# Order of the value products, transposes and projections within an attention head's slot

**Profile.** One profiled execution on the slowest core, in us unless ns is written; L12 is line 12 of the kernel. 1 busy time (PEld: TensorE's weight loads), 2 busy tenths in 40 slices (PEclk: granted clock), 3 DMA queues, 4 the chain that ended last, 5 costly groups with the idle time before them and its releaser, 6 DMA issues.

```text
span 3686.4 us, 62199 instructions
## 1 busy us (share of the span) xinstructions
PE 3597.9 (98%) x21300; PEld 2972.5 (81%) x21300; DVE 2655.5 (72%) x6298; ACT 2539.4 (69%) x5277; POOL 2241.1 (61%) x2312
## 2 busy tenths in 40 slices
PE   7999999999999999999999999999999998999998
PEld 6888888888888888887888888888888886788887
DVE  7888888888888888866555555555555554888886
ACT  6888989888889888864444444444444443888887
POOL 7777788778778787733333433334334333877874
PEclk9999999999999999999999999999999998999999
DMA  2112110010000100111000000000000001111111
GB/s 67 58 57 64 65 55 22 27 35 27 28 28 27 35 25 23 38 64 39 28 21 21 21 21 21 21 21 21 21 20 21 21 12 53 44 55 47 61 55 35
DMA packets 144175, 131.43 MB, mean 36 GB/s; under 512 B 6416, under 2 KB 142736, under 8 KB 143888
## 3 DMA queue, kind: packets, MB, share of 16 engines
q1 hardware_dynamic: 143888, 127.56, 10.8%
HBM read 93.99 MB, written 33.55 MB: 35 GB/s over the span
## 4 chain that ended last, share of the span: by engine, by line
PE 78%; ACT 10%; DVE 9%; issue 2%; POOL 1%; DMA 0%; POOLq 0%; DVEq 0%; ACTq 0%
PE L_front_ps L1708 13%; PE L_hp_ps L1779 9%; PE L_scores_ps L1708 9%; PE L_oT_ps L1008 9%; PE L_pT_ps L991 9%; PE L_scores_ps L971 7%; PE L_scores_ps L908 6%; ACT L_probs L670 6%; PE L_scores_ps L937 5%; PE L_ha_ps L1795 5%; PE L_scores_ps L921 4%; ACT L_pT L685 3%; DVE L_pT L809 2%; DVE L_probs L787 1%; DVE L_stats L405 1%
## 5 line engine op out<-in xcount | busy, mean ns | idle before, releaser
L566 POOL TENSOR_SCALAR L_probs<-L_probs,L_row_recip 128x512 f32<-128x512 f32 x1024 | 700.1, 700 | 271.0 <-DVE L_row_recip L796 266.7
L1473 POOL TENSOR_TENSOR L_a<-L_a_full,L_a 128x512 fp32r<-128x512 f32 x256 | 338.6, 1323 | 800.4 <-ACT L_a_full L1523 800.3
L670 ACT ACTIVATE L_probs<-L_probs,L_row_shift 128x512 f32<-128x512 f32 x1024 | 736.7, 720 | 111.8 <-DVE L_row_shift L787 108.9
L809 DVE TENSOR_TENSOR L_pT<-L_pT_ps,L_pT 128x512 fp32r<-128x512 f32 x1024 | 678.4, 683 | 66.2 <-ACT L_pT L685 55.3
L685 ACT ACTIVATE L_pT<-L_pT_ps 128x512 fp32r<-128x512 f32 x1024 | 582.2, 599 | 131.9 <-PE L_pT_ps L991 125.8
L787 DVE CUSTOM_DVE_ANT_0 L_probs<-L_scores_ps,L_mask 128x512 f32<-128x512 f32 x1024 | 651.0, 685 | 22.4 <-PE L_scores_ps L971 22.4
L1521 ACT ACTIVATE L_a<-L_a_full 128x512 fp32r<-128x512 f32 x256 | 161.9, 632 | 689.3 <-DVE L_a_full L1653 689.1
L1008 PE MATMUL L_oT_ps<-L_pT,L_v_sb 128*128 128x512 f32 x2048 | 602.9, 416 | 5.0 <-ACT L_oT_part L655 5.0
L991 PE MATMUL L_pT_ps<-ident,L_probs 128*128 128x128 f32 x4096 | 546.8, 276 | 9.0 <-POOL L_probs L566 6.9
L991 PEld LDWEIGHTS L_pT_ps<-ident,L_probs 128*128 128x128 f32 x4096 | 452.5, 141 | 107.7 <-issue 72.4
L971 PE MATMUL L_scores_ps<-L_kT,L_qT 64*128 64x512 f32 x3072 | 430.0, 409 | 9.7 <-DVE L_normed_x L755 5.8
(11 more groups left out here) (150 smaller groups left out, 5986.4 us busy)
## 6 DMA issues: line engine op xcount, KB each, us to landing
L_x_sb<-x SPq DMA_DIRECT2D x64, 512.0 KB, 4.0
res<-x SPq DMA_DIRECT2D x64, 512.0 KB, 3.8
x<-res SPq DMA_DIRECT2D x48, 512.0 KB, 3.5
L_adj_sb<-adj SPq DMA_DIRECT2D x48, 256.0 KB, 2.9
out<-res SPq DMA_DIRECT2D x16, 512.0 KB, 3.9
L_adj_sb<-adj_t SPq DMA_DIRECT2D x16, 256.0 KB, 4.2
L_first_stage<-L_qkv SPq DMA_DIRECT2D x2, 768.0 KB, 7.1
L_later_stage<-L_qkv SPq DMA_DIRECT2D x8, 192.0 KB, 2.5
```

The source lines that it names most:

```text
L566: nc.gpsimd.tensor_scalar(part, part, row_recip[:, h % 4, q:q + 1], 1.0, ALU.mult, ALU.mult,).then_inc(probs_ready, 1)
L670: nc.scalar.activation(part, part, ACT.Exp, bias=row_shift[:, h % 4, q:q + 1], scale=-1.0, accum_out=row_sum[:, h % 4, q:q + 1],).then_inc ...
L809: nc.vector.tensor_tensor(pT[LO][:, i % RING], pT_ps[:, i % BANKS], exact(pT[HI][:, i % RING]), ALU.subtract).then_inc(pT_lo, 1)
L1473: nc.gpsimd.tensor_tensor(a_sb[LO][:, t], a_full[:, t], exact(a_sb[HI][:, t]), ALU.subtract).then_inc(tanh_lo, 1)
```

**Starting point.**

- measured: 3693.05 us (median of 3)
- profiled execution: own time, span: 3688.29 us, 3686.4 us
- TensorE busy: 3597.9 us (98%)
- weight loads: 2972.5 us (81%)
- VectorE, ScalarE, GpSimd busy: 2655.5 us (72%), 2539.4 us (69%), 2241.1 us (61%)
- chain that ended last: TensorE 78%, ScalarE 10%, VectorE 9%, issue 2%, GpSimd 1%
- granted TensorE clock, mean: 0.994

**Computes.**

```
h = maximum(layernorm(x), 0)
q, k, v = split_heads(h @ Wq), split_heads(h @ Wk), split_heads(h @ Wv)
sim = where(adj, q @ k.T * HEAD ** -0.5, -big)        # 512 x 512 per head
out = softmax(sim) @ v
x = x + merge_heads(out) @ Wo + bo
```

**Patch.** TensorE's order within a slot changes. The projections follow the first two transposes directly; then come all eight value matmuls of head `h - 1` (four tiles, high and low part each); the last two transposes of head `h` end the slot. The orders of all other engines, the buffers and the waits attached to each step stay.

```diff
                 transpose(h, 0)
                 transpose(h, 1)
-                times_values(h - 1, 0)
-                times_values(h - 1, 1)
                 chunk("k", 0)
                 chunk("q", 1)
                 chunk("v", 0)
                 chunk("x0", 1)
                 chunk("x1", 1)
+                for t in range(RT):
+                    times_values(h - 1, t)
                 transpose(h, 2)
                 transpose(h, 3)
-                times_values(h - 1, 2)
-                times_values(h - 1, 3)
```

**Predicted.** The prediction took TensorE to set the time, with 78% of the chain. It took 26 us off and put 36 us on, net 10 us slower: 3702 us, between 3668 and 3738 us.

**After the run.** Change in run time: +1.1%.

| | before | after |
|---|---|---|
| measured, median | 3693.05 us (3692.92 to 3693.14) | 3732.3 us (3731.24 to 3734.98) |
| ratio, 95% interval | | 1.0108 (1.0096 to 1.0121) |
| span of the profiled execution | 3686.4 us | 3729.4 us |
| granted TensorE clock, mean | 0.994 | 0.993 |

The change costs 39 us. The mean granted clock (0.994 and 0.993) and the number of instructions (62199) are all but the same, so the time went into waits. The two profiled executions lie 43 us apart, because that of the kernel before was 4.8 us faster than its median and that of the changed kernel 1.1 us.

The account below looks back on a forecast made before the run.

Parts of the forecast that it names:

- The cushion before the first projection: TensorE's spare microsecond before the first projection writes the first scores' bank; predicted gone, arriving 3.3 us after the transposes start.
- the charge of 36 us: Slots where VectorE or ScalarE lags: the lag passes straight to TensorE, 0.14 us per head over 256 heads.
- The gain on TensorE: Eight value matmuls in one run: about 1.84 us instead of two times 1.01; 0.1 us per head, 26 us off.
- The 1.01 us it started from: Time four value matmuls were taken to hold TensorE, from start to start, before the change.
- The wait of the value products for the copies of the head before: Value matmuls on TensorE waiting for the previous head's copies; claimed to go, with no size given.

**Why the prediction was right in direction and short in size.**

**The main cause.** The last four value matmuls of a head used to run on TensorE between the last two transposes and the next scores. In that time ScalarE copied the transposed tiles out and VectorE subtracted the copies from PSUM (the remainders). With the four matmuls moved ahead, the scores follow the transposes directly, and VectorE is still at the remainders when they land. Its program order puts the masks behind the remainders, so in the second slot after an output projection the first mask starts 1.50 us after the scores instead of 0.99 (medians over all slots: 1.50 and 1.31). Moving these four matmuls alone made the kernel 33.3 us slower (3724.95 against 3691.65 us in the same runs); the whole change costs 39. Leaving only two matmuls behind the transposes in the changed order brought it back to 3694.75 us (against 3692.58 in the same runs), with the mask 1.03 us after the scores.

**Why half a microsecond counts.** In much of a batch VectorE and ScalarE are the slower side: in the chain before, a pair of heads takes them 15.06 us from mask to mask, without TensorE, and TensorE's two slots took 14.88. Once a mask starts late, its exponentials, the copies behind them and the remainders of the projections are all late, and TensorE meets this when it writes the next scores: they need the q projection's remainder, and PSUM banks that VectorE has read. TensorE's idle time there was 9.7 us before, 22.2 after and 25.4 with the last four moved alone; with two left behind it was 10.7 in the order of before and 6.0 in the changed order. These waits are only a part of the loss: between the two profiled executions TensorE's idle time rose by 19 us in all, and its busy time, in which the ends of matmuls are modelled, by 24 (3597.9 to 3621.9). A long output projection lets the others catch up, so the price comes back in each batch.

VectorE does not take up masks whose scores have landed, because they stand behind the remainders in its own order. The Trainium skill, Trainium Architecture — The Big Picture, section "Inside one NeuronCore", says that each engine has an instruction stream of its own and that the engines meet only through semaphores. The trace agrees: 1.50 us from scores to mask, with no wait for scores at all.

**The cushion before the first projection: right lag, wrong wait.** The first projection of a slot writes into the bank of the first scores and waits for their mask; the prediction feared that it would arrive too early. It had the remainders and the mask late by about the right times (3.4 us from the start of the transposes to the end of the mask, 3.15 measured after), and held them against that projection. The wait is met: in the chain after, the k projection starts right behind the mask, and its weight loads wait 11.8 us in all for masks, 0.2 before. But giving the k and q projections a bank of their own, without this wait, still left 3726.76 us, a ratio of 1.0099 (1.0082 to 1.0116) against 1.0108 (1.0096 to 1.0121) for the change. The times should have been held against the scores: from the start of the transposes the first scores are there after 0.97 + 0.99 = 1.96 us, the mask starts after 2.47 (1034.89 - 1032.42). That the charge of 36 us came near the 33.3 of this other path was in part luck: its 0.14 us per head was put on the wait of the projection.

**The gain on TensorE: the term that was mis-sized.** The prediction took 26 us off because eight value matmuls in a run should cost 0.1 us less than two runs of four. The chain has four at 0.93 to 0.94 us before and eight at 1.87 to 1.88 after: nothing is saved. The 1.01 us it started from, start to start, included the step to the next kind of matmul, which a moved run pays elsewhere. Slots in which TensorE alone sets the pace took 8.18 us before and 8.19 after; only slots with an output projection became shorter (in most batches from 12.38 to 12.17 us). The wait of the value products for the copies of the head before, which the prediction had going, stayed: 5.0 us before, 6.4 after. Without the 26 us the sum would have been 36 us slower, near the 39 measured. (Its own terms give 3703 us; it says 3702.)

**The two halves together.** Moving the first four value matmuls behind the projections, alone, gave 3685.99 us, 5.7 us faster. The parts add up to 33.3 - 5.7 = 27.6 us, the whole to 39, a difference not far beyond the noise of these ratios. With both halves all eight matmuls lie between a mask and the transposes that the next mask waits for: from mask through k and v projection, eight value matmuls, transpose, copy and remainders to the next mask takes 8.02 us, where ScalarE and VectorE alone took 7.57 before. In the traces the difference stands in the layer with eight heads: it grew by 19.3 us under the whole change, by 10.7 with the last four moved alone, and shrank by 2.3 with the first four moved alone. Without the wait of the k and q projections for the mask it grew by 12.7, so 6.6 of these 10.9 us go with that wait. The rest stays open, and removing the wait also took a bank from the transposes.

**What to carry to other kernels.**

Work on the busiest engine between a producer and the next thing its consumers must do is a head start for those consumers; before moving it, compare the consumers' whole path (here copy, two remainders, mask) with what the busy engine has left in between. In this kernel two matmuls, about half a microsecond, were enough, and the other six cost nothing in either of the two orders tried. Price a regrouping by the chain's time for each group, not by start to start, which holds the step between two kinds of work and pays it wherever the group goes.

**What the runs showed of the hardware.**

The weight load of the first scores, which use half the array's rows, stood idle 0.37 us behind value matmuls and 0.16 us behind transposes:

```profile
1014.65 1.23 PEld L971 LDWEIGHTS L_scores_ps<-L_kT,L_qT 64*128 64x128 f32 x12 [0.37 <-issue]
```

```profile
1033.38 1.24 PEld L971 LDWEIGHTS L_scores_ps<-L_kT,L_qT 64*128 64x128 f32 x12 [0.16 <-issue]
```

The first line is of the timeline before, the second of the one after. Behind transposes the idle time was under 0.2 us in 215 of 250 slots and about 0.35 in the others. Over the program the part of it that no other engine ended fell from 108.8 to 81.4 us, yet slots at TensorE's pace stayed at 8.18 and 8.19 us. In such a slot the idle time of all weight loads together hardly changed (1.44 and 1.40 us): what the scores' loads gained, those of transposes and value products lost. So no run here shows a price for it. The Trainium skill, TensorEngine Tiling (Array Packing), section "Key Properties", says that changing the tiling mode drains TensorE. The idle times agree: 0.16 to 0.37 us before the loads at a change between 64-row and full-array matmuls, at most 0.05 in the median at the commonest changes between two kinds of full-array matmuls; they were mostly shorter behind the shorter matmuls.
